# A graph network kernel: the edge attributes split in 17 chunks on VectorE, the source rows in one buffer

## What was changed

The attributes are laid out in 17 chunks of three units (384 columns each), with one buffer for the fp32 values and one for each part. VectorE does copies and subtractions, and works in place. The first chunk comes first in VectorE's setup; a later chunk is split in steps in quarters 0, 1 and 2 of every third unit, its parts are stored by SyncE's queue, and the next one is loaded behind the stores. ScalarE no longer takes part. `src_l` has one buffer, so its load waits for the one-hot rows of the unit before, and is issued after the unit's first stack load. Some memsets move ahead of the first wait. Three buffers of the later layers move to the memory that the loop leaves free.

```diff
 STACKED = TILES * P
-EA_CHUNKS = 3
-EA_N = EDGE_N * EDGE_F // P
+EA_UNITS = 3
+EA_CHUNKS = UNITS // EA_UNITS
+EA_E = EDGE_N // EA_CHUNKS
+EA_N = EA_E * EDGE_F // P
 K1 = HIDDEN + 1
...
         table_rest = conv_sb("table_rest", [P, P], bf16)
-        src_l = [conv_sb(f"src_l{s}", [P, ONEHOT * P], f16) for s in range(2)]
+        src_l = conv_sb("src_l", [P, ONEHOT * P], f16)
+        ea_now = conv_sb("ea_now", [P, EA_N], f32)
+        ea_part = [conv_sb(f"ea_part{k}", [P, EA_N], bf16) for k in range(SPLITS)]
         src_hot = [conv_sb(f"src_hot{s}", [P, WHOLE + 1, ONEHOT * P], bf16) for s in range(2)]
...
             sp.dma_start(src_rows_sb[:, :], src_rows).then_inc(rows_in, 16)
+
+            def load_attributes(c):
+                sp.dma_start(ea_now[:, :], edge_attr_flat[:, EA_N * c:EA_N * c + EA_N]).then_inc(ea_in, 16)
+
+            load_attributes(0)
             sp.wait_ge(x_row_zeroed, 1)
...
                 sp.dma_start(dst, src).then_inc(consts_in, 16)
-            n = EA_N // EA_CHUNKS
-            for k in range(EA_CHUNKS):
-                sp.dma_start(ea_flat[:, n * k:n * k + n], edge_attr_flat[:, n * k:n * k + n]).then_inc(ea_in[k], 16)
             late = [(w2_now[:, :, :], w2_flat), (fold_sb[:, :], fold), (vecs_sb[:, :], vecs)]
...
                 def load_l(u):
-                    s = u % 2
-                    if u >= 2:
-                        sp.wait_ge(src_hots, u - 1)
-                    sp.dma_start(src_l[s][:, :], l_rows[u:u + 1, BY_DMA * P:].to_broadcast([P, ONEHOT * P])).then_inc(l_in[s], 16)
+                    if u:
+                        sp.wait_ge(src_hots, u)
+                    sp.dma_start(src_l[:, :], l_rows[u:u + 1, BY_DMA * P:].to_broadcast([P, ONEHOT * P])).then_inc(l_in[u % 2], 16)
 
                 def load_stack(g):
-                    s = g % 2
+                    s, c = g % 2, STACKED * g // EA_E
+                    at = STACKED * g - EA_E * c
                     if g >= 2:
                         sp.wait_ge(hid_made, 2 * (g - 1))
-                    chunks = {(STACKED * g) % EA_N // n, (STACKED * g + STACKED - 1) % EA_N // n}
-                    for k in sorted(chunks):
-                        sp.wait_ge(ea_stored[k], 16 * SPLITS)
+                    sp.wait_ge(ea_stored, 16 * SPLITS * (c + 1))
                     for r in range(SPLITS):
-                        at = ONES + SPLITS * EDGE_F * r
-                        sp.dma_start(stack[s][at:at + SPLITS * EDGE_F, :],
-                                     ea_parts.rearrange("s k n -> (s k) n")[:, STACKED * g:STACKED * g + STACKED]).then_inc(stack_in[s], 16)
-
-                def store_parts(k):
+                        row = ONES + SPLITS * EDGE_F * r
+                        sp.dma_start(stack[s][row:row + SPLITS * EDGE_F, :],
+                                     ea_parts[c:c + 1, :, :, :].rearrange("c s k n -> (c s k) n")[:, at:at + STACKED]).then_inc(stack_in[s], 16)
+
+                def store_parts(c):
                     for m in range(SPLITS):
-                        sp.wait_ge(ea_split[m], k + 1)
-                        sp.dma_start(ea_parts[m:m + 1, :, :].rearrange("o k (j n) -> (o k j) n", n=EA_N)[:, n * k:n * k + n],
-                                     ea_part[m][:, n * k:n * k + n]).then_inc(ea_stored[k], 16)
-
+                        sp.wait_ge(ea_split[m], c + 1)
+                        sp.dma_start(ea_parts[c:c + 1, m:m + 1, :, :].rearrange("c s k (j n) -> (c s k j) n", n=EA_N),
+                                     ea_part[m][:, :]).then_inc(ea_stored, 16)
+                    if c + 1 < EA_CHUNKS:
+                        load_attributes(c + 1)
+
+                store_parts(0)
                 sp.wait_ge(table_made, 1)
                 for k in range(SPLITS):
                     sp.dma_start(table_rest[REST * k:REST * k + REST, :], table_parts[0:REST, WHOLE, k, :]).then_inc(table_rest_in, 16)
                 sp.wait_ge(l_rows_in, 16)
                 load_l(0)
-                load_l(1)
-                store_parts(0)
                 sp.wait_ge(ones_made, 1)
                 load_stack(0)
                 load_stack(1)
-                for k in range(1, EA_CHUNKS):
-                    store_parts(k)
+                load_l(1)
                 for g in range(2, GROUPS):
+                    if g % (2 * EA_UNITS) == 4 and g // (2 * EA_UNITS) + 1 < EA_CHUNKS:
+                        store_parts(g // (2 * EA_UNITS) + 1)
+                    load_stack(g)
                     if g % 2 == 0 and g // 2 + 1 < UNITS:
                         load_l(g // 2 + 1)
-                    load_stack(g)
                 sp.wait_ge(counts_kept, QUARTERS)
...
 
-            def split_attributes(k):
-
-                n = EA_N // EA_CHUNKS
-                at = slice(n * k, n * k + n)
-                act.wait_ge(ea_in[k], 16)
-                for m in range(SPLITS):
-                    if m:
-                        act.wait_ge(ea_rest[m - 1], k + 1)
-                    act.activation(ea_part[m][:, at], ea_left[m - 1][k % 2][:, :] if m else ea_flat[:, at], ACT.Copy).then_inc(ea_split[m], 1)
-
             def silu_now(Q):
...
             def merged():
-                for k in range(EA_CHUNKS):
-                    split_attributes(k)
                 act.wait_ge(ones_made, 1)
                 silu_now(0)
-                for k in range(EA_CHUNKS):
-                    act.wait_ge(ea_stored[k], 16 * SPLITS)
                 act.wait_ge(l_rows_in, 16)
...
             dve.memset(one_row[:, :], 1.0)
+            dve.memset(table_rest[:, :], 0.0)
+            for s in range(2):
+                dve.memset(stack[s][0:ONES, :], 1.0)
+            for b in range(3):
+                dve.memset(hid[b][:, :, HIDDEN:], 1.0)
             dve.wait_ge(first_in, 16 * FIRST)
...
 
-                dve.memset(table_rest[:, :], 0.0)
                 dve.wait_ge(x_row_in, 16 * 2)
...
 
-            def leave_attributes(k):
-
-                n = EA_N // EA_CHUNKS
-                at = slice(n * k, n * k + n)
-                if k >= 2:
-                    dve.wait_ge(ea_split[2], k - 1)
-                dve.wait_ge(ea_split[0], k + 1)
-                dve.tensor_tensor(ea_left[0][k % 2][:, :], ea_flat[:, at], ea_part[0][:, at], ALU.subtract).then_inc(ea_rest[0], 1)
-                dve.wait_ge(ea_split[1], k + 1)
-                dve.wait_ge(ea_rest[0], k + 1)
-                dve.tensor_tensor(ea_left[1][k % 2][:, :], ea_left[0][k % 2][:, :], ea_part[1][:, at], ALU.subtract).then_inc(ea_rest[1], 1)
+            def split_attributes(c, steps):
+
+                for m in steps:
+                    if m == 0:
+                        dve.wait_ge(ea_in, 16 * (c + 1))
+                        if c:
+                            dve.wait_ge(ea_stored, 16 * SPLITS * c)
+                    else:
+                        dve.wait_ge(ea_rest[m - 1], c + 1)
+                    dve.tensor_copy(ea_part[m][:, :], ea_now[:, :]).then_inc(ea_split[m], 1)
+                    if m < SPLITS - 1:
+                        dve.wait_ge(ea_split[m], c + 1)
+                        dve.tensor_tensor(ea_now[:, :], ea_now[:, :], ea_part[m][:, :], ALU.subtract).then_inc(ea_rest[m], 1)
 
...
                             dve.wait_ge(gathered, 2 * (u - 1))
-                    ins = dve.tensor_scalar(src_hot[s][:, c, :], src_l[s][:, :], columns_sb[:, c:c + 1], None, ALU.is_equal)
+                    ins = dve.tensor_scalar(src_hot[s][:, c, :], src_l[:, :], columns_sb[:, c:c + 1], None, ALU.is_equal)
                     if c == WHOLE:
...
             def merged():
+                split_attributes(0, range(SPLITS))
                 build_table()
                 dve.wait_ge(consts_in, 16 * CONSTANTS)
-                for s in range(2):
-                    dve.memset(stack[s][0:ONES, :], 1.0)
-                for b in range(3):
-                    dve.memset(hid[b][:, :, HIDDEN:], 1.0)
                 dve.tensor_scalar(side_cols[:, :], side_slots[:, :, 0], 0.0, None, ALU.is_ge).then_inc(ones_made, 1)
-                leave_attributes(0)
                 stack_weights()
                 prepare()
                 source_hots(0, range(WHOLE + 1))
-                for k in range(1, EA_CHUNKS):
-                    leave_attributes(k)
                 dve.wait_ge(prepared, 1)
...
                         count_hots(Q)
+                        if u % EA_UNITS == 0 and q < SPLITS and u // EA_UNITS + 1 < EA_CHUNKS:
+                            split_attributes(u // EA_UNITS + 1, [q])
                         if q == 0:
```

More of the change, by code:

```diff
@@ L82 @@
 assert GUARDS * GUARD == BLOCKS_C * SLOTS and QUARTER == BY_SIGN and H == 1 << H_BITS and P == 1 << P_BITS and SPLITS * REST <= P and UNIT * TILE_SLOTS == P
-assert max(len(r) for r in REACHED + CONV_REACHED) * P <= LP and EA_N % EA_CHUNKS == 0 and STACKED <= EA_N // EA_CHUNKS
+assert max(len(r) for r in REACHED + CONV_REACHED) * P <= LP and UNITS == EA_UNITS * EA_CHUNKS and EA_E % STACKED == 0
```

(18 more changed lines are left out.)

## The computation

```python
h = jax.nn.silu(edge_attr @ W1 + b1)
We = (h @ W2 + b2).reshape(-1, IN_C, OUT_C)
msg = jnp.einsum('ei,eio->eo', x[src], We)
summed = jax.ops.segment_sum(msg, dst, num_segments=N_NODES)
...
out = aggr + x @ root + bias
out = _layernorm(out, ln_w, ln_b)
return jax.nn.silu(out + x)
```

## Where the time went without the edit

| what | value |
|---|---|
| measured time, median | 792.63 us |
| profiled execution: its own time, its span | 791.92 us, 790.0 us |
| TensorE matmul busy | 657.1 us (83%) |
| VectorE busy | 556.7 us (70%) |
| ScalarE busy | 560.7 us (71%) |
| DMA, mean over the span | 60 GB/s |

### One profiled run, no edit

How to read it: one execution, slowest core, us unless ns; L and a number is a source line. 1 busy time by engine, 2 the same in 40 slices (tenths; PEclk the granted TensorE clock), 3 DMA queues, 4 the chain that set the end, 5 groups by cost and what they waited for, 6 DMA issues and landing times.

```text
span 790.0 us, 32294 instructions
## 1 busy us (share of the span) xinstructions
PE 657.1 (83%) x13121; PEld 580.1 (73%) x13121; DVE 556.7 (70%) x1802; ACT 560.7 (71%) x1557; POOL 418.7 (53%) x412
## 2 busy tenths in 40 slices
PE   0028999999999999999999999999999984596972
PEld 0027888888888888888888888888888852493962
DVE  5857877877787778777877787778777777633233
ACT  0357999999999999999999999999999931000002
POOL 0884676766676767677776776777766000000000
PEclk9968999999999999999999999999999955696885
DMA  8533222222222222222222222222222030000000
GB/s 284 181 128 82 61 54 54 66 59 56 53 65 59 56 54 64 59 58 51 65 58 60 51 65 58 60 50 66 57 63 46 26 76 2 13 5 1 3 3 12
DMA packets 46367, 47.10 MB, mean 60 GB/s; under 512 B 22194, under 2 KB 29617, under 8 KB 45831
## 3 DMA queue, kind: packets, MB, share of 16 engines
q1 hardware_dynamic: 33159, 41.60, 18.3%
q0 software_dynamic: 13056, 3.37, 5.1%
HBM read 39.17 MB, written 5.74 MB: 57 GB/s over the span
## 4 chain that ended last, share of the span: by engine, by line
PE 40%; ACT 39%; DVE 11%; issue 8%; DMA 1%; SPq 1%; ACTq 0%; DVEq 0%
PE bank L713 14%; ACT dense_src L998 14%; ACT adjacency L977 9%; ACT z_sb L989 8%; PE bank L882 7%; PE bank L769 7%; ACT hid_now L967 5%; PE bank L760 5%; PE bank L729 2%; ACT groups_sb L1003 2%; PE bank L715 2%; DVE conv_to_node L1310 1%; ACT ea_part L961 1%; DVE ea_left L1186 1%; PE bank L902 1%
## 5 line engine op out<-in xcount | busy, mean ns | idle before, releaser
L616 POOL DMA_INDIRECT x_src<-in_x_rows,src_all_sb x408 | 418.5, 1026 | 189.7 <-issue 128.4
L998 ACT ACTIVATE dense_src<-iota_all,sign_bias 128x128 bf16<-128x128 f16 x816 | 263.4, 418 | 1.5 <-issue 1.5
L713 PE MATMUL bank<-table_parts,src_hot 128*128 128x128 bf16 x3672 | 244.2, 221 | 15.2 <-DVE picked L1216 14.7
L713 PEld LDWEIGHTS bank<-table_parts,src_hot 128*128 128x128 bf16 x3672 | 222.1, 99 | 22.3 <-issue 15.5
L977 ACT ACTIVATE adjacency<-bank 128x600 fp8e4<-128x600 f32 x204 | 145.9, 715 | 47.8 <-PE bank L769 46.1
L1216 DVE TENSOR_TENSOR picked<-bank,mask 128x512 f32<-128x512 f32 x102 | 70.5, 691 | 121.5 <-issue 78.5
L1230 DVE TENSOR_SCALAR dense_key<-iota_all,tile_key 128x150 bf16<-128x150 f16 x816 | 155.4, 261 | 0.0
L760 PE MATMUL bank<-x_slot,hid_now 64*65 64x64 f32 x3264 | 141.8, 226 | 15.9 <-ACT z_sb L989 11.0
L760 PEld LDWEIGHTS bank<-x_slot,hid_now 64*65 64x65 f32 x3264 | 116.7, 136 | 30.7 <-issue 25.4
L989 ACT ACTIVATE z_sb<-bank 65x512 f32<-65x512 f32 x204 | 124.5, 610 | 0.7 <-PE bank L760 0.7
L1198 DVE TENSOR_SCALAR src_hot<-src_l,columns_sb 128x1024 bf16<-128x1024 f16 x204 | 92.0, 493 | 0.0
(11 more groups left out here) (170 smaller groups left out, 453.7 us busy)
## 6 DMA issues: line engine op xcount, KB each, us to landing
stack<-ea_parts SPq DMA_DIRECT2D x306, 48.0 KB
src_l<-l_rows SPq DMA_DIRECT2D x51, 256.0 KB
x_src<-in_x_rows,src_all_sb POOLq DMA_INDIRECT x408
ea_parts<-ea_part SPq DMA_DIRECT2D x9, 544.0 KB, 2.9
ea_flat<-in_edge_attr_flat SPq DMA_DIRECT2D x3, 1088.0 KB, 10.8
dst_all_sb<-in_dst_all SPq DMA_DIRECT2D x1, 408.0 KB, 3.2
tile_bases_sb<-in_tile_bases SPq DMA_DIRECT2D x1, 408.0 KB, 4.7
src_low<-in_side_bases SPq DMA_DIRECT2D x2, 204.0 KB, 5.0
```

Source lines behind the costliest of these rows:

```text
L616: pool.indirect_dma_start(out=x_src[b][:, t, :], out_offset=None, in_=table_x, in_offset=bass.IndirectOffsetOnAxis(ap=src_all_sb[:, UNIT * ...
L713: pe.matmul(gathered_ps(t), src_hot[u % 2][:, c, at:at + P], table_parts[:, c, k, :], start=(c == 0 and k == 0), stop=False, skip_group_ch ...
L998: ins = act.activation(dense_src[Q % AHEAD][:, t, :], iota_l[:, 0:P], ACT.Sign, bias=sign_bias[:, tile:tile + 1])
```

## A guess before measuring

TensorE was taken as nearly always busy in the loop, one unit per 11.3 us, with VectorE's chain deciding its start. Terms: -17.8 + 4.4 - 4.8 - 2 = -20 us, +8 us given back; 780 us, range 769 to 790.

## On the chip

New time over old: 1.0245, so slower.

The changed kernel took 811.62 us (median of 4 runs, 808.25 to 816.33) where the kernel before took 792.44 us: a ratio of 1.0245, interval 1.0204 to 1.0286. Forecast were 780 us and a range of 769 to 790. The profiled execution has a span of 809.2 us, 19.2 us more than before.

What follows compares the result with a forecast made beforehand.

Steps and rivals of the forecast that it cites:

- The gain at the start: VectorE's setup chain ahead of the loop: -17.8 + 4.4 - 4.8 - 2 = -20 us.
- two chunks of attributes out of the setup: VectorE's setup: second and third attribute chunk gone before the first pick, 17.8 us saved.
- a smaller first one: VectorE's setup: first attribute chunk shrinks from 6.9 us to five operations of 0.43 us, 2.1 us; 4.8 us saved.
- memsets moved: Setup: memsets that move ahead of the first load give another 2 us.
- a gather that comes into view: Setup: first gather, hidden behind the attribute chunks so far, now costs 4.4 us between first pick's end and next pick.
- An ordinary unit absorbs this in its waits for the gathers: Loop: VectorE running some 2.5 us later, from the late row load, costs nothing in ordinary units.
- The forecast landing: Loop: row load issued at about 314.7, estimated 2.7 us, lands near 317.4; VectorE wants it at 314.76.
- a unit with a split, 0.5 us late: Every third unit: two split steps before the second pick make x_slot 0 to 1 us late; sixteen times 0.5, +8 us.
- The forecast's own way to the slower side: Loop: row load lands a microsecond later still, TensorE waits 0.5 us in each of 50 units besides; 797 us.

## Afterwards

### Why the prediction was wrong

**The cause.** The kernel went from 792.44 to 811.62 us because of the place of one load in SyncE's queue. VectorE makes the masks of the next one-hot gather from a row of source numbers, and the load of that row is now issued behind a unit's three stack loads, which wait for TensorE's products. In one unit of the trace the row's buffer was free at 295.55, the queue stood until 298.11 for those products, and the load was issued at 299.97. One unit earlier it was issued at 287.91, and VectorE, which works strictly in order, could go on only 3.2 us later, after 2.52 us of idling; it idled so about once per unit (41 times between 110 and 600 us, 88.7 us). With the load put ahead of the stack loads again, and nothing else changed, the kernel took 771.52 us: the late place in the queue costs 40.1 us, twice the whole loss.

**The gain at the start was right.** The sum said 20 us: two chunks of attributes out of the setup, a smaller first one, memsets moved, and a gather that comes into view. The first of VectorE's picks from a gather came 20.6 us earlier (56.65 to 36.06), the wait for the gather was 4.37 us where 4.4 were taken (the two times that the forecast names for it give 4.6), and the first split took from 17.61 to 19.95 where 2.1 us were taken. The first read of the group sums came 20.65 us earlier (77.57 to 56.92). That this is again the same number is in part luck: the second pick came 22.6 us earlier, and 2 us were lost again in the first unit.

**What failed: "An ordinary unit absorbs this in its waits for the gathers".** "This" was a VectorE that runs some 2.5 us late. It was set against the time that VectorE idles in front of its picks, and that was 1.55 and 0.81 us in a unit of the kernel before (307.07 and 312.09), 2.4 us in all: no more than the delay. Nor is that idle time the place to look. The first thing behind the late row that another engine takes is the key for TensorE's count product. Before, the key was made 2.9 us ahead of its product (316.32 and 319.18). The forecast landing, 2.7 us after the issue, estimated from a larger store's 2.9 us, would have left 0.2 us of that; in the unit of the changed kernel it took 3.2 us (287.91 to 291.13), and TensorE waited 0.49 us for the key. Units without a split went from 11.26 to 11.59 us on average where nothing was forecast (34 of them, 11.2 us in all; one, whose clock fell behind a wait of 1.44 us for the key, has 2.6 us of that). With the splits taken out of the loop and the row still late, the kernel took 794.44 us, against 769.83 us with the row early: 24.6 us with no split at all. The reserve of an engine that works in order has to be read at each result that another engine takes, not as a sum of idle time per unit.

On such a load the Trainium skill, in "DMA: Bandwidth & Descriptors", section "Anatomy of one DMA — SWDGE (gpsimd) path", fits about 2.0 us plus the bytes at 436 GB/s for a load that GpSimd issues. An estimate by that page is 2.6 us for 256 KB; SyncE issued the load here, and the trace's 3.2 us decides. The page's "Rules for kernel authors" say to issue a transfer early and wait for it late; the pair of kernels above (811.62 and 771.52 us) agrees.

**What was mis-sized: a unit with a split, 0.5 us late.** Sixteen times 0.5 us, 8 us, had been put down for the split steps ahead of the second pick. Fifteen of the sixteen units lie behind the first read of the group sums; they went from 11.26 to 13.16 us on average, 1.9 us late, 28.4 us in all. The mechanism was the forecast one: the split stands ahead of the pick, and TensorE waits for the x_slot behind it. That wait was 1.28 us in the unit shown, and 1.09 to 1.29 us in fourteen of the fifteen. What the forecast had not in it at all is the clock. Behind nine of these waits TensorE's granted clock fell to its lower level; in the unit shown the half unit's gather then took 3.87 us (301.55 to 305.42) where it takes 2.25 us at the full clock (308.11 to 310.36), 1.6 us more. The lengths of the units show the two kinds: five of 12.1 to 12.3 us, and nine of 13.7 to 13.9 us. Nine times 1.6 us are 14 us, about half of the 28.4 us. Leaving the splits out brought back 17.2 us with the row late. With the row early the same splits cost 1.7 us, not clear of the runs' spread, and the clock falls behind no stall from the second unit to the last ones.

"TensorE: Matmul & The Clock Gate" in the Trainium skill, section "What's actually happening", says that the granted clock follows how busy the array has been. The trace agrees in part: with the row early, and no such stalls, the clock stayed whole from the second unit to the last ones, and in the unit shown it went from 1.00 to 0.56 behind 8.08 of 9.90 us busy. But behind a like stretch with 7.84 of 9.90 us busy it stayed at 1.00, so the busy time of such a stretch alone does not tell the two kinds apart.

**The sum, corrected.** -20.65 us for the start, +11.2 us for units without a split, +28.4 us for those with one, and 0.2 us behind the loop: +19.2 us, and the span grew by 19.2 us. The forecast's own way to the slower side, a row that lands a microsecond later still and costs TensorE 0.5 us in each unit, at 797 us, had the right place; half a microsecond was enough for it, but the price of the splits and the clock were not in it.

**The other explanations.** The single buffer is not the cause: with two buffers and the late place the kernel took 819.21 us and VectorE waited for the row as long (90.5 us against 88.7 us in the same stretch). Nor is the splits' work by itself, nor the traffic of attributes in the loop: both were in the kernel of 771.52 us.

### What to carry to other kernels

When a load moves in a queue, take the moment at which the wait ahead of it is fulfilled, add issue and landing, and compare that with the moment at which an in-order engine wants it; then follow that engine's next results one by one to whoever takes them, instead of setting the delay against its idle time. Two small delays on one engine are not priced one by one: the splits cost 1.7 us with the row early and 17.2 us with it late. A stall on a TensorE that was busy throughout can cost more than its length, since the granted clock may fall behind it.

### What the runs showed of the hardware

The clock fell behind stalls that were short: the one shown was 1.28 us, and the loss by the clock behind it, 1.6 us, was larger. It needed no split: with the splits out of the loop and the row late, it fell once, behind a wait of 1.45 us for the key. Not every stall did so, and the trace does not tell which will: of fourteen such stalls in units with a split (1.09 to 1.29 us) five ran on at the full clock, three of them of 1.28 us, as long as the one shown.
